# One product in place of two for the attention scores, v's bias as a row of its weight, and half of four weight splits moved to VectorE

## The chip, the cores and the metric

The kernel runs on 1 core of a Trainium2 chip. The metric is device microseconds of one execution. Before the change the median of 3 runs is 321.75 us (320.89 to 323.02).

## The reference, cut to what matters

Eight images of 3 x 256 x 256. Every image becomes 256 tokens (its rows) of width D = 256. What is computed, in short:

```python
gray  = einsum('bchw,c->bhw', x, (0.2989, 0.587, 0.114))
h     = (abs(conv3x3(gray, sx)) + abs(conv3x3(gray, sx.T))) / 2
n     = (h - mean(h)) / sqrt(var(h) + 1e-5)            # no weight and no bias behind it
q, k, v = n @ Wq.T + bq, n @ Wk.T + bk, n @ Wv.T + bv
h     = h + softmax(q @ k.T) @ v                       # within groups of 16 tokens, no scaling
n2    = layernorm(h)                                   # again without weight and bias
top 2 of 8 experts by softmax(n2 @ Wg.T), their weights made to sum to 1
out   = h + sum over the two experts of weight * ((a * sigmoid(b)) @ Wo.T + bo),
        where a, b = halves of n2 @ W1[e].T + b1[e]    # W1[e] is 1024 x 256
```

The rows of a normalised n sum to zero, since nothing is multiplied in or added behind the normalisation.

## The kernel before, in words

The kernel has three stages. The **front** (0 to about 145 us) does everything up to the choice of experts, image by image. The **expert stage** (about 157 to 267 us) runs 39 tiles of 128 rows that were scattered to HBM by expert, and the **last stage** (267 to 320 us) adds the two rows of each token and multiplies with Wo. The change touches the front alone, but for one wait ahead of the expert stage.

The front is a software pipeline of 11 steps, written out by hand for each engine: in step s the convolution of image s is done, the attention projections of image s-1 (`live(s - 1)`), the softmax product of image s-2, the gating of image s-3 and the scatter of image s-4. Each engine runs its own list in program order and meets the others at semaphores. The order within a step is:

- **TensorE**: `conv(s, 0)` (nine products and one with the halo rows, which waits for `halo_moved`), the transposes of `xn1` of image s-1 (L1154), `xn2_transpose(s-3)` (L1131, waits for `xn2_made`), `rank(s-4)` (L1139 and L1141), the transposes of `probs` (L1169), `conv(s, 1)`, `gate`, `attend` (L1122), then for image s-1 the products for q and k (`project`, L1103, 24 records), v (L1192, 12 records) and the scores (L1203).
- **ScalarE**: the high part of `xT` (L492), `probsT` (L499), the copy of `xn2T` (L471), `split_high` of one or two chunks of W1 (L457), `gray_high` of image s+1 (L453, waits for the convolution of image s), q and k with their biases out of PSUM (L519), the exponential of the gate (L524), `normalise` twice (L463: `xn1` of image s, `xn2` of image s-2) and the exponentials of the softmax (L542).
- **VectorE**: `gray_rest` of image s+1 (L773, L774), `topk_places` of image s-4 (L894 to L897), the low part of `xT` (L911), `edge_sum` (L825, waits for the convolution), `gray_low` (L779), the statistics of both norms (L807, L815) with the residual between them (L934), the top-k, the masked scores (L960) and v with its bias (L968).
- **GpSimd**: `scatter(s-4)` (four indirect DMAs, L659, waits for `places_made`), `inverse_deviation` of the first norm and of the second (L641 to L648, four small instructions each), `set_tokens`, then `split_low` of one or two chunks (L630, four pieces of 128 x 256 per chunk).
- **SyncE** issues the transfers: the residual, the next image, six halo rows of image s+1 (`halo`, L365, waits for `gray_split`), the next chunks of W1 (L352).

W1 is 16 chunks of 128 x 1024. `SPLIT_AT` says which chunks are split in which step: two each in steps 0 to 3, then one each in steps 4 to 9, and the last two in step 10. Matrices that need the accuracy are held as a high part in fp32r and a low part (the rest), and a product with both takes three terms (`three`), 12 products where a plain fp32r one would take 4; a plain fp32 product is recorded as two.

The image step that matters below can be read from the ranks: the rank of image s-4 stands on TensorE in step s directly behind the transposes of `xn2` of image s-3.

Before step 0 the weights of q, k and v are loaded to `stage_qkv` on SyncE's queue and split by ScalarE (L484) and VectorE (L803); the biases are loaded on ScalarE's queue behind `gray_high(0)`.

## Time and profile before

| | |
|---|---|
| median of 3 runs | 321.75 us (320.89 to 323.02) |
| the profiled execution's own time | 321.79 us |
| its span in the profile | 320.0 us |
| TensorE, busy share of the span | 83% |
| VectorE | 72% |
| GpSimd | 58% |
| ScalarE | 41% |
| front, to the rank of the last image | 143.9 us |
| expert stage, first to last product | 159.25 to 266.4 us |

The span is the time from the first to the last instruction of the record; the execution's own time is 1.8 us longer. The share of an engine is an average over three stages with different limits. In the timeline a row gives start, duration, engine, line, operation, output and input, the number of instructions merged into it, and in brackets the idle time before it with what ended it.

### The profile page before, as it was taken

What the parts mean: (1) busy time and instruction counts of PE and PEld (TensorE: products, weight loads), DVE (VectorE), ACT (ScalarE), POOL (GpSimd) and SP (SyncE); (2) the same over time, 40 slices, a digit from 0 to 9 for tenths busy, and PEclk for the clock granted to TensorE, in tenths of its full rate; (3) what the DMA queues carried; (4) which work ended last, traced back from release to release, by engine and by line L of the source; (5) the groups of instructions that cost most, each with busy time, mean ns of one, the idle gap of its engine ahead of it and who ended that gap; (6) DMA issues with size and microseconds to landing.
All of it is one profiled execution on the core that took longest, in us unless ns stands there. A gap on an engine that the chain in (4) does not pass through costs nothing.

```text
span 320.0 us, 6559 instructions
## 1 busy us (share of the span) xinstructions
PE 266.3 (83%) x1507; PEld 226.3 (71%) x1508; DVE 229.3 (72%) x658; ACT 130.9 (41%) x269; POOL 184.9 (58%) x276
## 2 busy tenths in 40 slices
PE   0376999998999988330299999999999999869996
PEld 0244988987889878230188887877878788559996
DVE  4934575987688576536158888888888988858894
ACT  1322758654674574340022332332332333246661
POOL 0006669698788788878413233233277777788820
PEclk9997999999999999955589999999999999969999
DMA  6665475265442661798224544564544443399922
GB/s 198 179 249 163 184 247 158 76 218 172 148 133 77 226 198 66 216 363 293 89 69 133 172 140 142 179 198 148 174 139 148 148 164 132 137 374 383 402 84 70
DMA packets 32884, 57.51 MB, mean 180 GB/s; under 512 B 4766, under 2 KB 23982, under 8 KB 32622
## 3 DMA queue, kind: packets, MB, share of 16 engines
q1 hardware_dynamic: 24256, 39.76, 38.9%
q0 software_dynamic: 4656, 14.46, 12.0%
q10 hardware_dynamic: 3950, 3.04, 3.0%
q8 instruction: 8, 0.13, 0.2%
q14 instruction: 14, 0.11, 0.1%
HBM read 38.45 MB, written 20.63 MB: 185 GB/s over the span
## 4 chain that ended last, share of the span: by engine, by line
PE 61%; POOL 12%; DMA 8%; DVE 7%; issue 5%; SPq 4%; ACT 2%; DVEq 0%; ACTq 0%; POOLq 0%
PE bank L1234 31%; PE both L1266 8%; PE both L1094 6%; POOL rows_in L659 5%; PE bank L1103 4%; PE both L1219 3%; POOL w_lo L630 2%; PE bank L1258 2%; SPq L365 2%; PE bank L1192 2%; POOL rstd L645 2%; DMA w_raw<-w1T 2%; DMA pair<-by_token 1%; DMA work<-consts 1%; DMA rows_in<-pads 1%
## 5 line engine op out<-in xcount | busy, mean ns | idle before, releaser
L1234 PE MATMUL bank<-w_hi,xT 128*128 x312 | 107.4, 409 | 1.4 <-DVE xT L1013 1.4
L1234 PEld LDWEIGHTS bank<-w_hi,xT 128*128 128x128 f32 x312 | 59.2, 190 | 14.9 <-issue 2.1
L1234 PE MATMUL bank<-w_lo,xT 128*128 x156 | 62.2, 399 | 0.0
L563 ACT ACTIVATE e_b<-e_b 128x512 f32<-128x512 f32 x39 | 24.7, 633 | 84.5 <-DVE e_b L1021 84.5
L1094 PE MATMUL both<-gray_r,front_w 128*128 128x512 f32 x144 | 42.3, 444 | 15.3 <-DVE gray_r L779 15.3
L630 POOL TENSOR_TENSOR w_lo<-w_raw,w_hi 128x256 fp32r<-128x256 f32 x64 | 48.7, 793 | 0.0
L1094 PEld LDWEIGHTS both<-gray_r,front_w 128*128 128x128 f32 x144 | 29.3, 212 | 21.6 <-issue 12.8
L710 POOL DMA_INDIRECT by_token<-e_a,work x20 | 19.5, 977 | 38.2 <-DVE work L1011 37.2
L710 POOL DMA_INDIRECT by_token<-work x19 | 18.6, 976 | 27.4 <-DVE work L1011 25.6
L1021 DVE TENSOR_TENSOR e_b<-bank,b_all 128x512 f32<-128x512 f32 x39 | 26.9, 691 | 9.8 <-issue 5.2
L1234 PEld LDWEIGHTS bank<-w_lo,xT 128*128 128x128 f32 x156 | 29.9, 192 | 5.4
L659 POOL DMA_INDIRECT rows_in<-work,place_i x24 | 24.0, 1001 | 9.9 <-issue 6.0
L1219 PE MATMUL both<-cst,e_in 128*128 128x128 f32 x78 | 15.1, 280 | 13.1 <-DMA e_in<-rows_in 13.1
L1103 PE MATMUL bank<-xT,front_w 128*128 128x256 f32 x192 | 25.2, 287 | 0.0
L701 POOL TENSOR_SCALAR cst<-bo_all,wsum 128x128 f32<-128x128 f32 x32 | 23.4, 730 | 2.6
L1103 PEld LDWEIGHTS bank<-xT,front_w 128*128 128x128 f32 x192 | 23.8, 188 | 0.4
L1219 PEld LDWEIGHTS both<-cst,e_in 128*128 128x128 f32 x78 | 11.0, 143 | 18.3 <-issue 13.2
L641 POOL TENSOR_SCALAR vare<-mv 128x2 f32<-128x2 f32 x16 | 3.8, 240 | 34.0 <-DVE mv L815 33.1
L558 ACT ACTIVATE xT<-both 128x256 fp32r<-128x256 f32 x39 | 14.3, 368 | 15.8 <-PE both L1219 15.8
L825 DVE TENSOR_REDUCE work<-both 128x256 f32<-128x512 f32 x16 | 10.3, 686 | 13.8 <-PE both L1097 13.8
L705 POOL TENSOR_TENSOR work<-work,cst 128x128 f32<-128x128 f32 x32 | 18.6, 580 | 2.7
L457 ACT ACTIVATE w_hi<-w_raw 128x1024 fp32r<-128x1024 f32 x16 | 16.5, 1056 | 6.2 <-DMA w_raw<-w1T 6.2
(147 smaller groups left out, 511.6 us busy)
## 6 DMA issues: line engine op xcount, KB each, us to landing
w_raw<-w1T SPq DMA_DIRECT2D x16, 512.0 KB, 4.3
pair<-by_token SPq DMA_DIRECT2D x16, 512.0 KB, 6.1
shared<-x SPq DMA_DIRECT2D x8, 768.0 KB, 6.9
e_in<-rows_in SPq DMA_DIRECT2D x38, 129.0 KB, 2.1
b_all<-b SPq DMA_DIRECT2D x8, 512.0 KB, 9.2
resid<-work SPq DMA_DIRECT2D x8, 256.0 KB, 3.8
work<-resid SPq DMA_DIRECT2D x16, 128.0 KB, 2.4
out<-result ACTq DMA_DIRECT2D x16, 128.0 KB, 2.6
```

Source lines behind the costliest of these rows:

```text
L563: act.activation(e_b[:, p], e_b[:, p], ACT.Tanh, scale=0.5).then_inc(S["e_sig_made"], 1)
L630: last = pool.tensor_tensor(w1_lo[:, cols], w1_raw_all[:, cols], w1_hi[:, cols].bitcast(F32), ALU.subtract)
L659: pool.indirect_dma_start(rows_in, bass.IndirectOffsetOnAxis(ap=place_i[:, 2 * u + t, k:k + 1], axis=0), xn2[u % NX][:, t, :], None).then_ ...
L701: pool.tensor_scalar(bias_part, bo_all[:, half * P:(half + 1) * P], wsum[:, t:t + 1], None, ALU.mult)\
L705: pool.tensor_tensor(row, row, bias_part, ALU.add).then_inc(S["c_biased"], 1)
L710: pool.indirect_dma_start(by_token, bass.IndirectOffsetOnAxis(ap=e_row[:, j:j + 1], axis=0), e_a[j % 4], None).then_inc(e_stored[j % 4], 16)
L1021: dve.tensor_tensor(e_b[:, p], ps_b[p][:, :], b1_all[:, ds(off + H, H)], ALU.add).then_inc(S["e_b_made"], 1)
L1094: pe.matmul(dst, band[:, g, 3 * k + dx, :], (gray_hi, gray_lo)[f][:, :, dx:dx + SIZE], start=(n == 0), stop=False)
L1103: last = pe.matmul(ps[:, m * SIZE:(m + 1) * SIZE], wqkv[w][:, g, k, m * P:(m + 1) * P], xT_f[:, f, k, :], start=(n == 0), stop=(n == 3 * K ...
L1219: last = pe.transpose(ps_et[p][:, k * P:(k + 1) * P], e_in[:, p, k * P:(k + 1) * P], ident)
L1234: last = pe.matmul(ps[:, :], xT_e[:, p, g, k, :], (w1_hi, w1_lo)[f][:, ds(off + k * 2 * H + col, H)], start=(n == 0), stop=(n == 3 * KD - 1))
L1266: last = pe.matmul(ps_y[p][:, 0:D], sumT[p][:, g, k, :], wo_h[:, f, k, :], start=(n == 0), stop=(n == 3 * KH - 1))
```

## The change

1. **One matrix for the scores.** The softmax of q k^T does not change if a term that is the same for all keys is added, and the rows of n sum to zero. The kernel takes the last column of Wq off the others and writes bq in its place (the same for Wk and bk), so that with a 1 as the last element of n each row gives q and k with their biases, and makes M of the two matrices once: four fp32 products of 128 x 256 in step 0, split into a high and a low part by ScalarE and VectorE. In the steps the scores are t = n M (12 records, `project_scores`) times n itself, whose transpose ScalarE copies whole out of PSUM (`xT_whole`). The 24 records of q and k are gone, and so are the four ScalarE instructions of L519: one copy of 128 x 512 with scale -1 makes `tT`.
2. **v's bias as a row.** The row of Wv's transpose that belongs to the last element is taken off all the others and bv put in its place. VectorE's addition L968 is gone; ScalarE copies v out of PSUM behind the exponential of the gate.
3. **Last element.** `normalise` of the first norm writes 255 of 256 columns; the last one stays 1.
4. **Half of four low parts.** For chunks 8 to 11 (steps 4 to 7 of GpSimd) GpSimd makes two of four pieces; VectorE makes the other half (128 x 512) in the next step, between the reciprocal and `edge_sum`. The expert stage waits for all four.
5. **Loads.** wv comes in three pieces and bv as a fourth on SyncE's queue, ahead of image 1; a row of wv spread over all partitions and both small biases go to the head of ScalarE's queue. VectorE waits for all nine loads behind its work on the halo weights.
6. `xn2_transpose` has a PSUM bank of its own and waits for `xn2T_made` instead of `k_made`.

```diff
@@ scalar, in the setup
+        act.dma_start(wv_base[:, :], wvT[D - 1].partition_broadcast(P)).then_inc(S["qkv_in"], 16)
+            act.dma_start(bqk[:, 0:KD], bq.rearrange("(k p) -> p k", p=P)).then_inc(S["qkv_in"], 16)
+            act.dma_start(bqk[:, KD:2 * KD], bk.rearrange("(k p) -> p k", p=P)).then_inc(S["qkv_in"], 16)
...
-        act.wait_ge(S["qkv_in"], 48)
-        for w in range(3):
-            act.activation(wqkv[w][:, 0], stage_qkv[:, w], ACT.Copy).then_inc(S["qkv_hi"], 1)
+        act.wait_ge(S["wv_based"], 2)
+        act.activation(wv[:, 0], stage_qkv[:, 2], ACT.Copy).then_inc(S["wv_hi"], 1)
@@ scalar, step s, behind xn2T_copy and ahead of split_high and gray_high
+            if live(s - 1):
+                if s >= 2:
+                    act.wait_ge(S["s_done"], s - 1)
+                act.wait_ge(S["xT_split"], s)
+                act.activation(xT_whole, ps_xT[:, :].rearrange("p (k n) -> p k n", k=KD), ACT.Copy).then_inc(S["xT_made"], 1)
             for c in SPLIT_AT[s]:
                 split_high(c)
             if live(s + 1):
                 gray_high(s + 1)
+            if s == 0:
+                act.wait_ge(S["m_done"], 1)
+                act.activation(scores_w[:, 0], ps_t[:, :].rearrange("p (k e) -> p k e", k=KD), ACT.Copy).then_inc(S["m_hi"], 1)
             if live(s - 1):
                 u = s - 1
-                for n, (done, made, ps, dst) in enumerate((("q_done", "q_made", ps_q, qT), ("k_done", "k_made", ps_k, kT))):
-                    act.wait_ge(S[done], u + 1)
...
+                act.wait_ge(S["t_done"], u + 1)
+                act.activation(tT, ps_t[:, :].rearrange("p (k n) -> p k n", k=KD), ACT.Copy, scale=-1.0).then_inc(S["t_made"], 1)
...
+            if live(s - 1):
+                u = s - 1
+                act.wait_ge(S["v_done"], u + 1)
+                if u >= 1:
+                    act.wait_ge(S["pv_done"], u)
+                act.activation(v_sb, ps_v[:, :].rearrange("p (t e) -> p t e", t=2), ACT.Copy).then_inc(S["v_made"], 1)
@@ gpsimd
+    SHARED = (8, 9, 10, 11)
-            for n in range(PIECES):
+            for n in range(PIECES // 2 if c in SHARED else PIECES):
@@ vector, setup
+        dve.wait_ge(S["qkv_in"], 16 * 9)
+        step(dve.tensor_tensor(stage_qk[:, :, 0:D - 1], stage_qk[:, :, 0:D - 1],
+                               stage_qk[:, :, D - 1:D].broadcast_to([P, 2 * KD, D - 1]), ALU.subtract))
+        dve.tensor_copy(stage_qk[:, :, D - 1], bqk[:, :]).then_inc(S["qk_based"], 1)
+        dve.tensor_tensor(stage_qkv[:, 2, 0], stage_qkv[:, 2, 0], wv_base[:, :], ALU.subtract).then_inc(S["wv_based"], 1)
...
+        dve.wait_ge(S["wv_hi"], 1)
+        dve.tensor_tensor(wv[:, 1], stage_qkv[:, 2], wv[:, 0].bitcast(F32), ALU.subtract).then_inc(S["wv_split"], 1)
@@ vector, step s, behind the reciprocal and ahead of edge_sum
+            if s >= 1 and s <= IMAGES and SPLIT_AT[s - 1][0] in SHARED:
+                c = SPLIT_AT[s - 1][0]
+                dve.wait_ge(S["w1_hi_made"], c + 1)
+                cols = slice((2 * c + 1) * H, (2 * c + 2) * H)
+                dve.tensor_tensor(w1_lo[:, cols], w1_raw_all[:, cols], w1_hi[:, cols].bitcast(F32), ALU.subtract)\
+                   .then_inc(S["w1_lo_shared"], 1)
@@ vector, end of step s
-                dve.wait_ge(S["v_done"], u + 1)
...
-                dve.tensor_tensor(v_sb, ps_v[:, :].rearrange("p (t e) -> p t e", t=2),
-                                  bv_all[:, :].unsqueeze(1).broadcast_to([P, 2, D]), ALU.add).then_inc(S["v_made"], 1)
+            if s == 0:
+                dve.wait_ge(S["m_hi"], 1)
+                dve.tensor_tensor(scores_w[:, 1], ps_t[:, :].rearrange("p (k e) -> p k e", k=KD),
+                                  scores_w[:, 0].bitcast(F32), ALU.subtract).then_inc(S["m_split"], 1)
@@ tensor, step 0 behind conv(0, 1)
+                pe.wait_ge(S["qk_based"], 1)
+                for m in range(KD):
+                    for k in range(KD):
+                        last = pe.matmul(ps_t[:, m * D:(m + 1) * D], stage_qkv[:, 0, k, m * P:(m + 1) * P], stage_qkv[:, 1, k, :],
+                                         start=(k == 0), stop=(k == KD - 1))
@@ tensor, step s
-                project(u, 0, ps_q, "q_done")
...
-                project(u, 1, ps_k, "k_done")
+                project_scores(u)
...
-                        last = pe.matmul(ps_s[:, t * P:(t + 1) * P], qT[:, m, t * P:(t + 1) * P],
-                                         kT[:, m, t * P:(t + 1) * P], start=(m == 0), stop=(m == KD - 1))
+                        last = pe.matmul(ps_s[:, t * P:(t + 1) * P], tT[:, m, t * P:(t + 1) * P],
+                                         xT_whole[:, m, t * P:(t + 1) * P], start=(m == 0), stop=(m == KD - 1))
```

## Rows read from the trace of the kernel before

**Rows 1.** Busy time by stretch: us, then busy and count of PE, PEld, DVE, ACT, POOL; clock, DMA share, GB/s.
```profile
96.60:109.30 12.70, 12.70 (x91) 11.62 (x89) 8.66 (x42) 7.79 (x18) 10.01 (x18) 1.00 0.50 167
```
**Rows 2.** Timeline of TensorE in the front: projection of q and k, then stall and ranks.
```profile
57.61 3.19 PE L1103 MATMUL bank<-xT,front_w 128*128 128x256 f32 x24
...
80.31 0.66 PE L1131 MATMUL bank<-cst,xn 128*128 128x128 f32 x4 [1.74 <-ACT xn L463]
80.81 0.17 PE L1139 MATMUL bank<-hit,before 128*128 128x16 bf16 x1
...
106.54 0.17 PE L1139 MATMUL bank<-hit,before 128*128 128x16 bf16 x1
...
118.21 0.17 PE L1139 MATMUL bank<-hit,before 128*128 128x16 bf16 x1
```
**Rows 3.** Timeline of GpSimd from step 3 to the last norm.
```profile
63.19 6.50 POOL L630 TENSOR_TENSOR w_lo<-w_raw,w_hi 128x256 fp32r<-128x256 f32 x8
...
77.73 1.13 POOL L645 TENSOR_TENSOR rstd<-vare,neg_half 128x2 f32<-128x2 f32 x1
...
79.22 2.78 POOL L630 TENSOR_TENSOR w_lo<-w_raw,w_hi 128x256 fp32r<-128x256 f32 x4
...
108.21 1.10 POOL L659 DMA_INDIRECT rows_in<-work,place_i  x1 [1.17 <-DVE place_i L897]
...
115.47 0.71 POOL L645 TENSOR_TENSOR rstd<-vare,neg_half 128x2 f32<-128x2 f32 x1
...
134.75 0.24 POOL L641 TENSOR_SCALAR vare<-mv 128x2 f32<-128x2 f32 x1
```
**Rows 4.** Timeline of SyncE: halo issues of steps 0, 1 and 2.
```profile
25.22 4.06 SPq L365 DMA_DIRECT2D halo<-gray_r  x6
...
35.69 4.06 SPq L365 DMA_DIRECT2D halo<-gray_r  x6
...
46.37 4.08 SPq L365 DMA_DIRECT2D halo<-gray_r  x6
```
**Rows 5.** Timeline of TensorE: the halo products of steps 1, 2 and 3.
```profile
30.49 0.48 PE L1097 MATMUL both<-halo 128*128 128x512 f32 x1 [1.40 <-DMA halo<-gray_r]
...
40.95 0.47 PE L1097 MATMUL both<-halo 128*128 128x512 f32 x1
...
52.38 0.40 PE L1097 MATMUL both<-halo 128*128 128x512 f32 x1
```
**Rows 6.** Timeline of ScalarE in steps 1 and 3.
```profile
31.93 2.00 ACT L457 ACTIVATE w_hi<-w_raw 128x1024 fp32r<-128x1024 f32 x2
33.84 0.63 ACT L453 ACTIVATE gray_r<-shared 128x512 fp32r<-128x512 f32 x1
...
54.19 0.59 ACT L471 ACTIVATE work<-bank 128x512 f32<-128x512 f32 x1
```
**Rows 7.** Timeline of VectorE: setup, low part of xT, gray images, places.
```profile
23.12 1.29 DVE L825 TENSOR_REDUCE work<-both 128x256 f32<-128x512 f32 x2 [5.23 <-PE both L1097]
...
32.07 0.69 DVE L911 TENSOR_TENSOR xT<-bank,xT 128x512 fp32r<-128x512 f32 x1 [2.48 <-ACT xT L492]
...
65.21 1.11 DVE L774 SCALAR_TENSOR_TENSOR shared<-shared 128x512 f32<-128x512 f32 x1
...
107.23 0.16 DVE L897 SCALAR_TENSOR_TENSOR place_i<-best_f,place_f 128x4 int32<-128x4 f32 x1
...
118.89 0.44 DVE L897 SCALAR_TENSOR_TENSOR place_i<-best_f,place_f 128x4 int32<-128x4 f32 x1
```
**Rows 8.** Timeline of TensorE: the wait of step 1, and two plain fp32 products of `attend`.
```profile
25.25 3.84 PE L1094 MATMUL both<-gray_r,front_w 128*128 128x512 f32 x9 [2.16 <-DVE gray_r L779]
...
84.51 1.11 PE L1122 MATMUL bank<-work,soft 128*128 128x256 f32 x4
```
**Rows 9.** Transfers of the setup: kilobytes each, us from issue to landing.
```profile
work<-wvT SPq DMA_DIRECT2D x1, 256.0 KB, 8.2
bqk<-bq ACTq DMA_DIRECT2D x1, 1.0 KB, 2.7
```

More of the change, by code:

```diff
@@ L163, in _build @@
     xn2T = work[:, 3080:3592].rearrange("p (k n) -> p k n", k=KD)
-    qT = work[:, 3592:4104].rearrange("p (k n) -> p k n", k=KD)
-    kT = work[:, 4104:4616].rearrange("p (k n) -> p k n", k=KD)
+    tT = work[:, 3592:4104].rearrange("p (k n) -> p k n", k=KD)
+    xT_whole = work[:, 4104:4616].rearrange("p (k n) -> p k n", k=KD)
     v_sb = work[:, 4616:5128].rearrange("p (t w) -> p t w", t=2)
@@ L170, in _build @@
     stage_qkv = work[:, 3592:3592 + 3 * KD * D].rearrange("p (w k e) -> p w k e", w=3, k=KD)
+    stage_qk = work[:, 3592:3592 + 2 * KD * D].rearrange("p (w d) -> p w d", w=2 * KD)
     htap = soft[0:HALO, 0:24].rearrange("p (n f) -> p n f", f=6)
@@ L335, in _ @@
         load_image(0)
-        sp.dma_start(stage_qkv[:, 0], wqT.rearrange("(k p) e -> p k e", p=P)).then_inc(S["qkv_in"], 16)
-        sp.dma_start(stage_qkv[:, 1], wkT.rearrange("(k p) e -> p k e", p=P)).then_inc(S["qkv_in"], 16)
-        sp.dma_start(stage_qkv[:, 2], wvT.rearrange("(k p) e -> p k e", p=P)).then_inc(S["qkv_in"], 16)
+        sp.dma_start(stage_qkv[:, 0], wq.rearrange("(k p) d -> p k d", p=P)).then_inc(S["qkv_in"], 16)
+        sp.dma_start(stage_qkv[:, 1], wk.rearrange("(k p) d -> p k d", p=P)).then_inc(S["qkv_in"], 16)
+        for k, lo, hi in ((0, 0, P), (1, 0, P - 16), (1, P - 16, P - 1)):
+            sp.dma_start(stage_qkv[lo:hi, 2, k], wvT[k * P + lo:k * P + hi, :]).then_inc(S["qkv_in"], 16)
+        sp.dma_start(stage_qkv[P - 1:P, 2, 1], bv.unsqueeze(0)).then_inc(S["qkv_in"], 16)
         load_image(1)
@@ L462, in normalise @@
             for t in range(2):
-                last = act.activation(dst[:, t, 0:D], rows[:, t, :], ACT.Identity, bias=shift_by[:, norm, t:t + 1],
+                cols = slice(0, D - 1 if norm == 0 else D)
+                last = act.activation(dst[:, t, cols], rows[:, t, cols], ACT.Identity, bias=shift_by[:, norm, t:t + 1],
                                       scale=rstd[:, norm, t:t + 1])
@@ L471, in xn2T_copy @@
             act.activation(xn2T, ps_xn2T[:, :].rearrange("p (k n) -> p k n", k=KD), ACT.Copy).then_inc(S["xn2T_made"], 1)
+        act.dma_start(wv_base[:, :], wvT[D - 1].partition_broadcast(P)).then_inc(S["qkv_in"], 16)
+        with nc.allow_non_contiguous_dma(reason="256 values each"):
+            act.dma_start(bqk[:, 0:KD], bq.rearrange("(k p) -> p k", p=P)).then_inc(S["qkv_in"], 16)
+            act.dma_start(bqk[:, KD:2 * KD], bk.rearrange("(k p) -> p k", p=P)).then_inc(S["qkv_in"], 16)
         act.wait_ge(S["bands_made"], 6)
@@ L798, in _ @@
         dve.tensor_copy(before[:, :], early[:, 2 * P:3 * P]).then_inc(S["before_made"], 1)
-        for w in range(3):
-            dve.wait_ge(S["qkv_hi"], w + 1)
-            dve.tensor_tensor(wqkv[w][:, 1], stage_qkv[:, w], wqkv[w][:, 0].bitcast(F32), ALU.subtract)\
-               .then_inc(S["qkv_split"], 1)
+        dve.wait_ge(S["qkv_in"], 16 * 9)
[3 more added lines that the diff above has]
+        dve.tensor_tensor(stage_qkv[:, 2, 0], stage_qkv[:, 2, 0], wv_base[:, :], ALU.subtract).then_inc(S["wv_based"], 1)
+        dve.tensor_tensor(stage_qkv[0:P - 1, 2, 1], stage_qkv[0:P - 1, 2, 1], wv_base[0:P - 1], ALU.subtract)\
+           .then_inc(S["wv_based"], 1)
+        dve.wait_ge(S["wv_hi"], 1)
+        dve.tensor_tensor(wv[:, 1], stage_qkv[:, 2], wv[:, 0].bitcast(F32), ALU.subtract).then_inc(S["wv_split"], 1)
         def sums(norm, rows, t):
@@ L1127, in xn2_transpose @@
             pe.wait_ge(S["xn2_made"], u + 1)
-            pe.wait_ge(S["k_made"], KD * min(u + 2, IMAGES))
+            if u >= 1:
+                pe.wait_ge(S["xn2T_made"], u)
             for k in range(KD):
@@ L1153, in _ @@
                     pe.wait_ge(S["xT_split"], u)
+                else:
+                    pe.wait_ge(S["ones_set"], 1)
                 for k in range(KD):
@@ L1172, in _ @@
                 conv(s, 1)
+            if s == 0:
+                pe.wait_ge(S["qk_based"], 1)
[3 more added lines that the diff above has]
+                                         start=(k == 0), stop=(k == KD - 1))
+                last.then_inc(S["m_done"], 1)
             order = ((gate, s - 3), (attend, s - 2)) if live(s) else ((attend, s - 2), (gate, s - 3))
```

66 lines of the change are left out of this document (25 added, 41 removed).

## The prediction

> **What bounds the kernel now.** I read first the stretches of the page and then the timeline of each engine. In image steps 6 and 7 TensorE is busy in all of its 12.70 us, GpSimd in 10.01 and VectorE in 8.66 [rows 1]; read by shares alone, whatever leaves TensorE is gained. The rows of GpSimd say less. TensorE stood still for 1.74 us in step 5 for the second norm [rows 2]: GpSimd made eight pieces of low parts in one go (6.50 us [rows 3]), and the scatter and the two norms stood behind them. From the rank of step 7 (106.54) to that of step 8 (118.21) no convolution is left for TensorE, and the distance is still 11.67 us [rows 2]. Its parts: the places on VectorE until the scatter starts at 108.21, 1.67 us; four indirect DMAs and two norms to the end of the second `rstd` at 116.18 [rows 3], 7.97 us; then the last small instruction, `normalise` on ScalarE and the transposes, 2.03 us. This is a **loop**: the rank stands behind the transposes of xn2, xn2 needs the norm, the norm stands behind the scatter on GpSimd, and the scatter needs the places of the rank before. TensorE's own round is 12.7, the loop's 11.7, so the loop is hidden by 1.0 us and no more.
>
> **TensorE's saving.** 24 records of q and k take 3.19 us from start to modelled end [rows 2]; 12 of them go, and as neighbours overlap I take 1.5 us for each of eight images, 12 us in all. TensorE's round would be 11.2. The scores stay as they are.
>
> **Steps 5 to 8.** The round becomes the loop's 11.7, not 11.2: 1.0 us for each step where TensorE bounded it. The removed pieces don't shorten the loop: GpSimd makes them behind both norms, and then waits for the places (1.17 us idle before 108.21 [rows 3]). Half of 2.78 us [rows 3] makes that wait longer by 1.4 us. The one thing in the loop that they touch is `place_i`, 0.44 us beside GpSimd's pieces and 0.16 beside none [rows 7]. VectorE's new half, 128x512, I price at 0.69 us, as the same operation has it [rows 7]. It stands ahead of `edge_sum`, where VectorE waits for the convolution in any case, and costs nothing; if that wait were gone it would be 0.69 us in each of four steps. v's addition leaves VectorE and becomes a ScalarE copy behind the gate's exponential: it ends before the first norm is there, so nothing is gained or lost; without that cover it is 0.59 [rows 6] ahead of `normalise`.
>
> **Steps 1 to 3.** Here the halo rows are the limit. From SyncE's first issue to its last are 3.4 us (six in 4.06, each 0.63), and TensorE's halo product of step 1 starts 5.27 us after the first issue (25.22 to 30.49) [rows 4, 5]. For step 2 that is 35.69 + 5.27 = 40.96, and the product started at 40.95: halo and TensorE are level, so TensorE's saving is worth nothing there. ScalarE now does worse. The whole copy of xT stands ahead of the splits and waits for the low part, which ends at 32.76 [rows 7]; with 0.59 for the copy [rows 6] the splits start at 33.3 instead of 31.93, and `gray_high` at 35.2 instead of 33.84. The low part of the gray image then starts at 35.8 and ends at 36.5; SyncE started at 35.69. **Loss 0.8 us** at step 2. In step 3 the halo would be there at 46.37 + 5.27 = 51.64, TensorE took it at 52.38: 0.74 of slack. The same delay is 0.6 there (the copy waits again), so the step can give back 0.1: still 0.7 late. In step 4 the copy of xn2T already covers the wait for the low part, so the copy costs its own 0.5 against the 0.3 that VectorE had in hand behind `gray_high`: another 0.2. So GpSimd's eight pieces, at 63.19 [rows 3], start 0.9 later, and the chain behind them (pieces, scatter, two norms, rank at 80.81) has nothing that the change shortens.
>
> **Setup.** Four plain fp32 products of 128x256 cost twice the two of `attend`: 2.2 us at most at full clock [rows 8], 4.4 at half. Between the images TensorE waits 2.16 us for the gray image [rows 8] and 1.40 for the halo [rows 5], 3.56 together; the price lies between nothing and 0.8. I take nothing, as the cover holds 2.2 whole and most of 4.4. VectorE's preparation (1.3 + 0.2 + 0.35 + 0.35, ScalarE 0.6, then 0.7; scaled from 0.69 and 0.59 for 512 columns [rows 6, 7]) is 2.3 us more than the three low parts that it replaces and has the 5.23 us idle before 23.12 as cover [rows 7]. The last of the three weights took 8.2 us to land [rows 9], which with its issue at 3.3 is 11.5; three more issues of 0.6 make that some 13, and VectorE comes to them behind the halo weights at 14.4.
>
> **The sum.** Rank of step 5: 80.81 + 0.9 = 81.7. Three loops of 11.67 lead to 116.7. In step 6 two things are added: the gray image of step 7, one part of which takes 1.11 us beside GpSimd's pieces [rows 7], now starts right behind the masked scores and holds the places by 0.3; and one scatter DMA was 0.15 slower in step 5. Rank of step 8: 117.1, before 118.21 [rows 2]: 1.1 us gained. `place_i` is 0.16 instead of 0.44 behind it: 0.3. From there to the second norm of the last image (134.75 [rows 3]) GpSimd scatters, norms and splits nearly without a gap, and beyond it nothing is changed. Total 1.4. The profiled execution took 321.79 us, level with the median of 321.75: **320.4 us**.
>
> **A rule against the trace.** GpSimd's pieces and VectorE's work disturb each other here: the gray image's part is 1.11 us beside the pieces, `place_i` 0.44 instead of 0.16 [rows 7], and `rstd` 1.13 instead of 0.71 where a gray image ran beside it [rows 3]. The Trainium skill says in "SBUF — State Buffer", section "Who interferes with whom", that a VectorE instruction with two inputs in SBUF contends with a GpSimd instruction that reads SBUF; by that rule the trace agrees, and VectorE's new halves would hurt if they met GpSimd's. They meet the scatter instead, so the sum stays 320.4 with it or without it.
>
> **The rivals.**
> *TensorE's 12 us are gained whole* (310 us): the loop would have to be shorter than 11.2 once TensorE is lighter. Against it stands the distance 106.54 to 118.21. Chance 0.04.
> *The copy of xT costs nothing in steps 1 to 3*, if the halo lands earlier than in step 1 or the splits don't wait: 0.9 for the loss, and up to 1.5 that steps 3 and 4 then give; 318.0 us. For it: only one halo wait is in the trace. Chance 0.16.
> *Gray images fall on GpSimd's norms.* Without v's addition a gray image starts 0.6 us earlier, 0.4 behind the end of the second norm. If it comes on it, each of the two norms costs 0.4 (1.13 against 0.71 [rows 3]), in three steps: 2.4 us, 322.8 us. Chance 0.13.
> *Slower: the wait for nine loads.* Nothing waited for the biases before; now VectorE, and with it the gray image of step 1, stands behind the last of nine loads, two of them of single words (2.7 us each in a quiet queue [rows 9]) at a time when image 0, the weights and image 1 all come in. From the end of that wait to the end of gray image 1 I count 4.9 us, and ScalarE wants it at 23.8: loads that land after 18.9 us cost their lateness in full. At 24, the setup ends 5.1 later: 325.5 us. Against it: the largest of these loads took 8.2 us. Chance 0.07.
> My forecast keeps 0.60.
>
> **The range.** It reaches down to the copy that costs nothing, with 0.4 for a run's spread, 317.6, and up past the gray images with the 0.8 of the setup products at half, 323.3. Left out are the full gain, the late loads and the rims of the others, 0.2 together. A change under 1% (3.2 us) is what a measurement of this kernel can't tell from none. Faster by more: 0.04 + two thirds of 0.16, 0.15. Slower by more: 0.07 and a rim of the others, 0.09. Within: 0.76.
>
> **What would show each step.** Ranks at 81.7, 93.5, 105.5 and 117.1 us, so a distance of 11.7 to 12 in steps 5 to 8, with TensorE waiting for xn2 or probs in each; GpSimd idle for over 2 us before the scatters of steps 5 to 7; TensorE waiting for the halo in steps 2 and 3; `gray_high` of step 1 at 35.2; VectorE's halves at 0.69 us, with idle time before `edge_sum` behind them; the four setup products over before 27 us. I am wrong if the ranks stand 11.2 apart, if the rank of step 5 comes before 80.8, or if the first `edge_sum` starts after 23.2.

## The result, and the profile after

The changed kernel takes **326.89 us** in the median of 4 executions (326.25 to 331.88), the kernel before 322.15 (320.89 to 323.02) beside it: a ratio of 1.0144, 95% interval 1.0093 to 1.0195. One of the four, 331.88 us, is left out of the ratio as a disturbed one. The time is 4.7 us longer where 1.4 less was forecast, and lies outside the range. The profiled execution took 327.40 us with a span of 325.6, before 321.79 with 320.0.

From the page of the changed kernel: busy time of the engines, the granted TensorE clock in 40 slices, and the shares of the chain that ended last.

```profile
PE 264.0 (81%) x1419; PEld 221.4 (68%) x1420; DVE 229.1 (70%) x658; ACT 130.6 (40%) x259; POOL 180.4 (55%) x268
...
PEclk9998999999599995755559999999999999989999
...
PE 52%; POOL 11%; DVE 11%; DMA 8%; issue 7%; SPq 5%; ACT 4%; DVEq 0%; ACTq 0%; POOLq 0%
```

TensorE's share of the chain that ended last fell from 61% to 52%. Look at the clock. Before, the slices read `9997999999999999955589...`: full but for a 7 in slice 4 (24 to 32 us, the nine products of 3.84 us [rows 8]) and the gap ahead of the expert stage. Now there is a 5 in slice 11 (81 to 90 us) and a 5 and a 7 where image 7 leaves the front (from 122 us): half speed, 1.2 of 2.4 GHz, in the middle of the front. The timeline of TensorE in the changed kernel (start, duration, what is done, in brackets the idle time before it) shows what stood ahead of each:

```profile
25.05 2.36 PE L1113 MATMUL both<-gray_r,front_w 128*128 128x512 f32 x9 [1.77 <-DVE gray_r L790]
30.32 0.47 PE L1116 MATMUL both<-halo 128*128 128x512 f32 x1 [2.91 <-DMA halo<-gray_r]
...
31.27 3.64 PE L1113 MATMUL both<-gray_r,front_w 128*128 128x512 f32 x9
...
53.79 0.47 PE L1116 MATMUL both<-halo 128*128 128x512 f32 x1 [1.31 <-DMA halo<-gray_r]
...
81.59 0.87 PE L1179 MATMUL bank<-cst,shared 128*128 128x128 f32 x4 [2.96 <-ACT shared L468]
83.20 1.11 PE L1152 MATMUL bank<-cst,xn 128*128 128x128 f32 x4 [0.74 <-ACT xn L468]
84.11 0.22 PE L1160 MATMUL bank<-hit,before 128*128 128x16 bf16 x1
...
84.53 4.19 PE L1113 MATMUL both<-gray_r,front_w 128*128 128x512 f32 x9
...
97.68 0.17 PE L1160 MATMUL bank<-hit,before 128*128 128x16 bf16 x1
...
110.09 0.17 PE L1160 MATMUL bank<-hit,before 128*128 128x16 bf16 x1
...
119.93 0.66 PE L1179 MATMUL bank<-cst,shared 128*128 128x128 f32 x4 [1.31 <-ACT shared L468]
121.62 0.66 PE L1152 MATMUL bank<-cst,xn 128*128 128x128 f32 x4 [1.03 <-ACT xn L468]
122.11 0.17 PE L1160 MATMUL bank<-hit,before 128*128 128x16 bf16 x1
...
126.73 2.91 PE L1122 MATMUL bank<-xT,front_w 128*128 128x256 f32 x12
...
132.96 0.17 PE L1160 MATMUL bank<-hit,before 128*128 128x16 bf16 x1 [1.83 <-issue]
```

Nine convolution products take 2.36 us at full clock; at 31.27 they take 3.64 and at 84.53 4.19. The 12 projections take 1.58 to 1.77 elsewhere and 2.91 at 126.73. Ahead of each slow place TensorE had waited: 2.91 us, 2.96 and 0.74, 1.31 and 1.03 (and 0.47 at 123.30). The windows of the same kernel (us, busy and count of PE, PEld, DVE, ACT, POOL; granted clock, DMA share, GB/s) tie them together:

```profile
78.60:81.60 3.00, 0.04 (x2) 0.01 (x1) 0.85 (x2) 1.09 (x2) 2.61 (x6) 1.00 0.94 316
81.60:84.50 2.90, 2.16 (x12) 1.69 (x13) 0.10 (x1) 2.34 (x7) 1.84 (x5) 0.55 0.79 272
84.50:88.00 3.50, 3.50 (x10) 2.82 (x9) 1.69 (x6) 2.33 (x4) 1.88 (x2) 0.50 0.09 32
...
124.00:129.00 5.00, 5.00 (x22) 4.73 (x21) 3.01 (x17) 1.19 (x2) 4.07 (x4) 0.50 0.23 83
129.00:133.00 4.00, 2.17 (x18) 1.99 (x16) 2.42 (x9) 2.28 (x5) 3.72 (x9) 0.92 0.16 41
```

In the first TensorE is idle and the clock still granted whole; in the next one it has fallen (0.55), and in 84.50 to 88.00 and 124 to 129 it is at the lower level while TensorE works without a pause. From 129 on it is back (0.92). The Trainium skill says in "TensorE: Matmul & The Clock Gate", section "What's actually happening", that the throttled state is the default and that activity releases it; the trace agrees, with 0.50 in the windows behind the waits.

The other rows that matter are GpSimd's (first fence) and those of VectorE, ScalarE and SyncE (second), timelines of the changed kernel:

```profile
51.57 0.69 POOL L652 TENSOR_SCALAR neg_mean<-mv 128x2 f32<-128x2 f32 x1
52.35 1.13 POOL L655 TENSOR_TENSOR rstd<-vare,neg_half 128x2 f32<-128x2 f32 x1
...
65.73 6.54 POOL L640 TENSOR_TENSOR w_lo<-w_raw,w_hi 128x256 fp32r<-128x256 f32 x8
...
78.93 1.15 POOL L655 TENSOR_TENSOR rstd<-vare,neg_half 128x2 f32<-128x2 f32 x1
...
123.77 1.43 POOL L669 DMA_INDIRECT rows_in<-work,place_i  x1 [1.92 <-DVE place_i L913]
...
130.75 2.77 POOL L640 TENSOR_TENSOR w_lo<-w_raw,w_hi 128x256 fp32r<-128x256 f32 x4
```
```profile
35.40 0.62 ACT L457 ACTIVATE gray_r<-shared 128x512 fp32r<-128x512 f32 x1
...
37.09 4.06 SPq L369 DMA_DIRECT2D halo<-gray_r  x6
...
85.59 0.67 DVE L936 TENSOR_TENSOR w_lo<-w_raw,w_hi 128x512 fp32r<-128x512 f32 x1
...
96.03 1.27 DVE L784 SCALAR_TENSOR_TENSOR shared<-shared 128x512 f32<-128x512 f32 x1
...
130.78 0.72 DVE L888 TENSOR_TENSOR hit<-chosen_all 128x16 bf16<-128x16 bf16 x1
...
131.60 0.58 DVE L893 TENSOR_TENSOR earlier<-earlier,hit 128x8 bf16<-128x8 bf16 x1
```

**The account by ranks**, against [rows 2] and the ranks not shown there (66.12, 93.82, 126.42, 143.86):

| | before | after | lost so far |
|---|---|---|---|
| rank of step 4 | 66.12 | 67.33 | 1.2 |
| rank of step 5 | 80.81 | 84.11 | 3.3 |
| rank of step 6 | 93.82 | 97.68 | 3.9 |
| rank of step 8 | 118.21 | 122.11 | 3.9 |
| rank of step 9 | 126.42 | 132.96 | 6.5 |
| last rank | 143.86 | 149.56 | 5.7 |
| first expert transposes | 157.21 | 163.13 | 5.9 |

So 3.3 us are lost by step 5, 0.6 in steps 5 to 7, 2.6 in step 8; behind the front the kernels take the same (162.8 before, 162.5 after). Up to step 5 three delays add: the slow convolution and the later halo (SyncE starts at 37.09, before at 35.69 [rows 4]) 1.4; the norms of step 2, where a gray image falls on `neg_mean` and `rstd` (0.69 and 1.13 instead of 0.22 and 0.71), 0.9; the copy of xT 0.2 more. GpSimd's eight pieces so start at 65.73 instead of 63.19 [rows 3]. The last 0.8: the first indirect DMA 1.46 instead of 1.22 us, the transposes of xn2 at half clock 0.4, and little else; the collision at 78.93 was there before too, one norm later [rows 3].

The 2.6 of step 8 have two parts. 1.2 are products at half clock, less what the removed projections give: VectorE gets the gate's exponentials 8.30 us behind the rank of step 8 (at 130.41), before 7.06. The other 1.4 aren't TensorE's. The top-k of VectorE now falls on GpSimd's pieces at 130.75, and its small instructions take 0.72 and 0.58 us where before, clear of the pieces, they took 0.17 and 0.16; TensorE waits 1.83 us for them at 132.96 instead of 0.75. Both parts go when the waits of step 8 are filled (e12_fill_8: `hit` 0.17, wait 0.51), so the collision follows from the delay in this kernel; no run changes it by itself.

### The profile page after: what moved, and what is told of

Its sections match the earlier page's. It is cut to its first block, busy times and chain, and to the rows that moved or that the text cites. A ratio compares the mean times of both kernels' runs of the same rounds, so it can differ in the third digit from the quotient of the medians.

```text
span 325.6 us, 6364 instructions
## 1 busy us (share of the span) xinstructions
PE 264.0 (81%) x1419; PEld 221.4 (68%) x1420; DVE 229.1 (70%) x658; ACT 130.6 (40%) x259; POOL 180.4 (55%) x268
## 3 DMA queue, kind: packets, MB, share of 16 engines
q0 software_dynamic: 4656, 14.46, 11.7%
q10 hardware_dynamic: 3950, 3.04, 3.2%
## 4 chain that ended last, share of the span: by engine, by line
PE 52%; POOL 11%; DVE 11%; DMA 8%; issue 7%; SPq 5%; ACT 4%; DVEq 0%; ACTq 0%; POOLq 0%
PE bank L1263 31%; PE both L1296 8%; POOL rows_in L669 4%; SPq L369 3%; PE both L1248 3%; PE bank L1288 2%; POOL rstd L655 2%; PE both L1113 2%; POOL w_lo L640 2%; DMA pair<-by_token 2%; DVE soft L823 1%; DMA w_raw<-w1T 1%; DMA rows_in<-pads 1%; DMA work<-consts 1%; DVE gray_r L790 1%
## 5 line engine op out<-in xcount | busy, mean ns | idle before, releaser
L640 POOL TENSOR_TENSOR w_lo<-w_raw,w_hi 128x256 fp32r<-128x256 f32 x56 | 41.2, 768 | 0.0
L1040 DVE TENSOR_TENSOR e_b<-bank,b_all 128x512 f32<-128x512 f32 x39 | 26.9, 690 | 11.2 <-issue 7.0
L669 POOL DMA_INDIRECT rows_in<-work,place_i x24 | 25.3, 1056 | 13.1 <-DVE place_i L913 7.2
L1248 PEld LDWEIGHTS both<-cst,e_in 128*128 128x128 f32 x78 | 11.2, 145 | 18.7 <-issue 13.6
L1044 DVE TENSOR_TENSOR e_a<-bank,b_all 128x512 f32<-128x512 f32 x20 | 13.8, 688 | 3.9 <-PE bank L1263 3.2
L1044 DVE TENSOR_TENSOR work<-bank,b_all 128x512 f32<-128x512 f32 x19 | 13.1, 690 | 4.7 <-PE bank L1263 4.3
```

What stands on the lines that cost most here:

```text
L640: last = pool.tensor_tensor(w1_lo[:, cols], w1_raw_all[:, cols], w1_hi[:, cols].bitcast(F32), ALU.subtract)
L669: pool.indirect_dma_start(rows_in, bass.IndirectOffsetOnAxis(ap=place_i[:, 2 * u + t, k:k + 1], axis=0), xn2[u % NX][:, t, :], None).then_ ...
L1040: dve.tensor_tensor(e_b[:, p], ps_b[p][:, :], b1_all[:, ds(off + H, H)], ALU.add).then_inc(S["e_b_made"], 1)
L1044: dve.tensor_tensor(e_a[b], ps_a[p][:, :], b1_all[:, ds(off, H)], ALU.add).then_inc(S["e_a_read"], 1)
L1248: last = pe.transpose(ps_et[p][:, k * P:(k + 1) * P], e_in[:, p, k * P:(k + 1) * P], ident)
```

## The experiments

Theories: **clock** (TensorE made lighter waits longer, and the work behind the waits runs at 1.2 GHz), **copy** (ScalarE's copy of xT ahead of the splits), **halves** (VectorE's low parts beside the scatter), **loop** (rank, places, scatter, two norms, rank: bounds steps 5 to 8). Each was run in rounds beside the kernel before; "expert" is the start of the first expert transposes in the profiled execution, whose own time can be 2 us from the median (e2_noshare 323.62, e5_twice 322.57, e3_copy_late 326.02).

| run | median us | ratio, 95% interval | expert |
|---|---|---|---|
| changed kernel | 326.89 | 1.0144 [1.0093, 1.0195] | 163.13 |
| e1_fill | 323.19 | 1.0050 [1.0019, 1.0080] | 158.72 |
| e5_twice | 324.61 | 1.0071 [1.0035, 1.0108] | 158.08 |
| e12_fill_8 | 323.61 | 1.0081 [1.0040, 1.0122] | 159.06 |
| e11_fill_1 | 328.04 | 1.0208 [1.0120, 1.0295] | 160.92 |
| e3_copy_late | 324.21 | 1.0101 [1.0046, 1.0156] | 159.63 |
| e7_fill_copy | 320.71 | 0.9948 [0.9917, 0.9980] | 156.68 |
| e15_fill_5_8_copy | 322.68 | 1.0006 [0.9974, 1.0038] | 157.40 |
| e2_noshare | 325.75 | 1.0146 [1.0102, 1.0190] | 157.83 |
| e8_fill_copy_noshare | 321.19 | 0.9962 [0.9940, 0.9983] | 156.25 |
| e6_before_share | 323.59 | 1.0047 [1.0016, 1.0077] | 156.93 |
| e4_gray_late | 325.01 | 1.0122 [1.0077, 1.0167] | 159.43 |
| e9_scatter_late | 324.41 | 1.0078 [1.0049, 1.0106] | 159.95 |
| e10_copy_scatter_late | 323.08 | 1.0031 [1.0004, 1.0059] | 158.07 |
| e13_order | 319.77 | 0.9916 [0.9879, 0.9953] | 154.55 |
| e14_order_fill | **318.00** | 0.9891 [0.9842, 0.9939] | 152.06 |
| e16_before_order | 323.96 | 1.0060 [1.0025, 1.0095] | 158.85 |

The median of the kernel before beside them was 321.67 to 322.25 us, and that of the changed kernel rests on four executions. Differences below are of medians. By the ratios some are smaller: 3.0 instead of 3.7 us for e1_fill, 2.0 instead of 3.3 for e12_fill_8, 1.4 instead of 2.7 for e3_copy_late. The intervals stand apart for the changed kernel against e1_fill, e1_fill against e7_fill_copy and e16_before_order against e13_order; those of e3_copy_late, e5_twice and e12_fill_8 overlap that of the changed kernel.

### Filling TensorE's waits

**e1_fill** makes products twice or three times right ahead of the waits, into the same PSUM and with the same result:

```diff
# shortened
+            if (u, k) in ((1, 0), (5, 0)):
+                for n, (g, f, dx) in enumerate(three(range(3))):
+                    pe.matmul(dst, band[:, g, 3 * k + dx, :], ...)   # the nine once more
-                for k in range(KD):                                  # transposes of the last image
+                for k in (range(KD) if live(s) else 3 * list(range(KD))):
-                for t in range(2):                                   # scores of the last image
+                for t in (2 if s == IMAGES - 1 else 1) * [0, 1]:
```

> The changed kernel with more work for TensorE and nothing else: the nine products of the first convolution half of images 1 and 5 are made twice, the scores of image 6 twice, and the transposes of image 7 three times, all in stretches where TensorE waits in the changed kernel (2.9 us, 3.0 us, 1.3 and 1.0 us). Theory A, the granted clock: the waits let the clock fall to half behind them, and the slow stretches (3.64 and 4.19 us for nine products instead of 2.36, 2.91 us for 12 projections instead of 1.77) cost 1.3 + 2.3 + 2.6 us. Filled, the clock stays up and the time falls by 4 to 6 us, to 321 to 323. Theory B, waits and ports on the other engines: the clock is only a mark of the waits, the time stays at 326 to 327 or rises by up to 1 us.

323.19 us: 3.7 less than the changed kernel, with more work and nothing else altered; each of its nine executions is faster than all four of the changed kernel. Its nine products of (5, 1) take 2.36, and from the rank of step 8 to that of step 9 are 6.55 us instead of 10.85. One slow place is left, products of (2, 1) with 3.08 us behind a halo wait of 2.22. **e5_twice** makes all 12 projections of every image twice, so that TensorE is as heavy as before:

```diff
-            for m in range(KD):
+            for m in 2 * list(range(KD)):      # project_scores
```

> The changed kernel with the 12 projections of every image made twice, so that TensorE has as many products as before the change (24 for each image) and all else is as changed. Theory A, the granted clock: the added 1.5 us per image lie where TensorE would wait anyway or keep its clock up; the long waits of steps 5 and 8 shrink as before the change; 322 to 325, faster than the changed kernel although it does more work. Theory B, waits and ports alone: TensorE's own round gets 1.5 us longer in every step and is at best hidden; 327 to 331.

324.61 us, 2.3 less than the changed kernel, though 96 of its products add nothing. The added work of the other engines is still there, so it isn't what costs these 2.3 us; the waits of the lighter TensorE are, though the two intervals overlap a little (1.0108 and 1.0093).

**e12_fill_8** has the filling of steps 7 and 8 alone, **e11_fill_1** that of image 1 alone:

> The changed kernel with the filling of steps 7 and 8 alone (scores of image 6 twice, transposes of image 7 three times). Theory A: projections of step 8 at full clock, the rank of step 9 comes 2.2 us earlier behind that of step 8 (8.5 us or less instead of 10.85), 2 us less than the changed kernel, 324.5 to 325. Theory B: no change.

> The changed kernel with the filling of image 1 alone. Theory A: conv(1, 1) at full clock, 1.3 us; nothing behind it changes, so the falls at steps 5 and 8 stay: 325.3 to 325.8, that is 1.1 to 1.6 us less than the changed kernel. Theory B: no change.

Step 8 alone brings 3.3 us by the medians, where 2 were expected: 6.56 us between the ranks of steps 8 and 9. In its profiled execution the rank of step 7 is at 108.08, already 2.0 earlier than in the changed kernel, though the code is the same up to there: products of (5, 1) took 3.04 us and not 4.19. That part isn't the filling's. Image 1 alone **missed**: 328.04 us, no gain at all. Its own place went as forecast (halo wait 0.78, nine products of (1, 1) 2.37, rank of step 5 at 82.08), but products of (2, 1) took 3.73 and of (5, 1) 3.90, two of four executions, at a mean clock of 0.906, took 329.6 and 329.8, and in the profiled one two slices of the last stage stand at 0.7 and 0.8 of full clock where the changed kernel has 0.8 and 0.9. In other company the same filling is worth something: **e15_fill_5_8_copy** is e7_fill_copy (below) without it.

> e7_fill_copy (320.7) without the filling of image 1. If that filling is worth its 1.3 us, 322.0; if, as e11 suggests, it is worth nothing, 320.7.

322.68 against 320.71: 2.0 us (intervals that just touch, 0.9974 and 0.9980). Where a slow stretch falls once one wait is closed couldn't be foreseen here: in e2_noshare and e9_scatter_late, whose code for step 1 is that of the changed kernel, products of (1, 1) took 2.35 and 2.36 us behind halo waits of 2.88 and 2.91, and those of (2, 1) were slow (3.84 and 3.79). Only with the waits of steps 1, 5 and 8 closed and the copy late did every slice of the clock up to 126 us read 9 (e7_fill_copy, e8_fill_copy_noshare, e14_order_fill).

### The copy of xT

**e3_copy_late** moves the copy behind `gray_high`; **e7_fill_copy** has this and the filling of e1_fill:

```diff
# shortened: "xT_whole copy" stands for the activation and its two waits
-            xT_whole copy                       # ahead of split_high
             for c in SPLIT_AT[s]:
                 split_high(c)
             if live(s + 1):
                 gray_high(s + 1)
+            xT_whole copy
```

> The changed kernel with ScalarE's whole copy of xT moved behind the splits and the high part of the gray image. Theory A: halo rows come 0.8 us earlier in step 2 and 0.6 in step 3, but the clock still falls at step 1; the long wait of step 5 starts earlier and is as long. 1 to 1.5 us less, 325.5. Theory B: the copy's place is a main cause, 2 us or more less. If the copy had no part in it, no change; then gray_high of step 1 starts no earlier than 35.4 us.

> The filling of e1_fill and the late copy of e3_copy_late together. If clock and the copy's place are two separate causes, their gains add: 3.5 and 2.4 us less than the changed kernel, 320.5 to 321.5. If the late copy only gained because it let the clock fall less, the sum is that of the filling alone, 323.

The copy moved alone gives 2.7 us (324.21, intervals that overlap), on top of filling 2.5 (323.19 to 320.71, intervals apart), and both together 6.2, so the two add to within 0.2. In step 1 they don't add, they stand side by side: `gray_high` starts at 35.40 in the changed kernel, at 34.96 with filling alone, where the copy and the splits hold it, at 34.90 with the copy late alone, where it waits 1.45 us for the slow products of (1, 1), and at 33.50 with both. Timeline of TensorE in e7_fill_copy:

```profile
30.15 0.47 PE L1119 MATMUL both<-halo 128*128 128x512 f32 x1 [0.79 <-DMA halo<-gray_r]
...
30.82 2.36 PE L1116 MATMUL both<-gray_r,front_w 128*128 128x512 f32 x9
...
81.50 2.36 PE L1116 MATMUL both<-gray_r,front_w 128*128 128x512 f32 x9
```

### The halves on VectorE

**e2_noshare** takes them from the changed kernel, **e8_fill_copy_noshare** from e7_fill_copy, and **e6_before_share** puts them alone into the kernel before:

```diff
-    SHARED = (8, 9, 10, 11)
+    SHARED = ()
```

> The changed kernel with the halves of chunks 8 to 11 back on GpSimd. Theory A: nothing in the loop of the ranks depends on them, within 0.5 us of the changed kernel. Theory B: the first indirect DMA of each scatter takes 1.10 us again instead of 1.42, because VectorE's half no longer runs beside it, 0.3 us in each of four steps, so 1.3 us less; on the other side places beside GpSimd's pieces cost 0.3 more again in two or three steps. 325.5 to 327.5 in both, and the row of the indirect DMA tells them apart.

> e7_fill_copy with the halves back on GpSimd. The indirect DMA (0.3 us less) and the places beside GpSimd's pieces (0.3 us more) cancel, so within 0.6 us of e7_fill_copy. If the sharing costs by itself, as 325.75 against 326.9 without the filling hints, 0.7 to 1.2 us less.

> The kernel before the change with nothing but the halves of chunks 8 to 11 moved to VectorE. Both theories: TensorE is busy in steps 5 to 7, so what it does there is hidden; 321 to 322.5. If the first indirect DMA at 1.42 us beside VectorE's half reaches the end, up to 1 us more.

e2_noshare takes 325.75 us, which isn't to be told from 326.89; e8_fill_copy_noshare is 0.5 slower than its partner, less than the intervals can part. The steps say why the halves are an exchange. Timeline of GpSimd and of VectorE in e2_noshare:

```profile
108.73 1.11 POOL L669 DMA_INDIRECT rows_in<-work,place_i  x1 [0.84 <-DVE place_i L913]
```
```profile
107.44 0.47 DVE L913 SCALAR_TENSOR_TENSOR place_i<-best_f,place_f 128x4 int32<-128x4 f32 x1
```

Without the halves `place_i` takes 0.47 us beside GpSimd's pieces and the first indirect DMA 1.11; with them 0.16 and 1.42 to 1.44. Either way the ranks of steps 7 and 8 stand 12.0 apart (106.75 and 118.75 here). e6_before_share **missed** (321 to 322.5 expected, 323.59 measured). In the profiled execution (323.49) its front is no later than before, 156.93 against 157.21; the loss lies behind it. Windows of the kernel before (first) and of e6_before_share:

```profile
157.00:165.00 8.00, 6.84 (x24) 5.38 (x25) 2.90 (x7) 1.78 (x4) 0.00 (x0) 0.67 0.13 35
```
```profile
157.00:165.00 8.00, 7.05 (x20) 5.35 (x21) 2.12 (x6) 1.50 (x4) 0.00 (x0) 0.52 0.14 33
...
290.00:300.00 10.00, 9.95 (x80) 9.53 (x80) 8.08 (x14) 6.05 (x11) 8.83 (x14) 0.95 1.01 399
```

The expert stage begins at half clock in both, and in e6_before_share stays there longer: 20 products in the window instead of 24. In the last stage (290 to 300 us) its clock is 0.95, in the kernel before 1.00. Over all profiles of this study the time from the first expert transposes to the end varies from 162.3 to 164.8 us with code that is the same there. That is no part of a change, and it hides effects of 1 us. What sets it off in e6_before_share, and whether its other nine executions lose in the same place, stays open: one was profiled.

### The gray image behind the halves

> The changed kernel with the gray image of s+1 made by VectorE behind the low part of xT and ahead of edge_sum, instead of first in step s. Theory A: the two norms of step 2 and step 4 run without a neighbour (0.71 us for rstd instead of 1.13 to 1.15), which shortens GpSimd's chain by 0.85 us in each, and TensorE's waits with it, perhaps below the length at which the clock falls: 1.5 to 4 us less. Theory B: the same 1.7 us and no more, with 1 us given back where the gray image now meets a scatter or holds edge_sum: 325 to 326.5.

```diff
# shortened
-            if live(s + 1): gray_rest(s + 1)     # ahead of topk_places
             ...                                  # places, low part of xT, half of w1
+            if live(s + 1): gray_rest(s + 1)     # ahead of edge_sum
```

325.01 us, against 326.89. The norms of steps 2 and 4 are spared (`rstd` 0.71 to 0.73 in all), but in step 2 the gray image (1.21 and 0.69 us) now stands in front of `edge_sum`, which had 1.16 us of waiting: the halo product of step 3 is at 55.42, in the changed kernel at 53.79. Most of that lateness is older, from step 1, where products of (1, 0) and (1, 1) took 3.45 and 4.19 us. What the placement does by itself isn't settled by one profile.

### Cutting the loop

If the scatter stands behind the pieces on GpSimd, the norms no longer wait for the places. **e9_scatter_late** does that, and behind step 7 it puts the scatters of images 4 and 5 behind a norm and its pieces too (not shown); **e10_copy_scatter_late** has this and the copy late:

```diff
# shortened
-            if live(s - 4):
-                scatter(s - 4)
             inverse_deviation(0, s, ...)         # and the second norm, tokens
             for c in SPLIT_AT[s]:
                 split_low(c)
+            if live(s - 4):
+                scatter(s - 4)
```

> The changed kernel with one thing in GpSimd's order changed: in each step the two norms and the pieces come first and the scatter of image s-4 last, so that no norm stands behind a scatter. The loop of rank, scatter, norms and transposes is cut. If that loop is what holds steps 5 to 8 and makes TensorE wait 3 us in step 5 (and the clock fall there and in step 8), the ranks from step 5 on stand 11.2 to 11.7 us apart instead of 12.0 to 13.6, the rank of step 5 comes 3 us or more earlier, and the time falls by 5 to 8 us to 319 to 322. If the loop is not the cause, the norms come no earlier and the time stays at 326 to 327; if the scatters pile up behind the last image, at most 3 us are gained.

> e9_scatter_late with ScalarE's copy of xT behind the high part of the gray image too. Copy and loop touch different steps, so their gains should add: 2 us less than e9_scatter_late, 317 to 320, below both kernels. The wait for the halo of step 1 is still there, so one stretch at half clock remains.

e9_scatter_late takes 324.41 us, 2.5 less than the changed kernel and not the 5 to 8 of the loop alone; it is what was expected if the scatters pile up behind the last image. e10_copy_scatter_late **missed** (317 to 320 expected, 323.08 measured). The loop is gone: from step 5 to step 8 the ranks of e10_copy_scatter_late stand 11.73, 11.74 and 11.61 us apart, and that of step 8 is at 113.66, 8.5 earlier than in the changed kernel. But the tail gave it back. Timelines of GpSimd and of TensorE in e10_copy_scatter_late:

```profile
133.56 0.19 POOL L678 COPY work<-cst 128x2 f32<-128x2 f32 x1 [3.65 <-DMA rows_in<-work,place_i]
```
```profile
134.68 1.11 PE L1152 MATMUL bank<-cst,work 128*128 128x128 f32 x4 [8.87 <-ACT work L468]
```

xn2 of image 7 takes the buffer of image 4, whose scatter had only just been issued; the write waits 3.65 us for it to land and TensorE 8.87. **e13_order** scatters image 4 before the pieces of chunk 12 and image 5 right behind the last norm, **e14_order_fill** adds the filling of image 1 and of steps 7 and 8, and **e16_before_order** is the kernel before with GpSimd's order of e13_order alone:

> e10_copy_scatter_late with the end of GpSimd's list set right: scatter of image 4 ahead of the pieces of chunk 12, scatter of image 5 directly behind the norm of image 7, its tokens only then. If the gain of the front was lost there, the rank of the last image comes at 136 to 138 us instead of 140.6 and the time is 318 to 320.5. If GpSimd's sheer amount of work holds the end, nothing changes: 323.

> e13_order with the filling of image 1 and of steps 7 and 8. If the one stretch at half clock left in step 1 still reaches the end, 1.3 us less than e13_order; if the halo rows of step 2 hide it, the same within 0.5 us.

> The kernel before the change, with GpSimd's order of e13_order alone. TensorE bounds it with a round of 12.7 us; only its wait of 1.74 us in step 5 and what stands behind step 8 can go: 318.5 to 321. The difference to e13_order, which has 12 products less per image, is what the saving brings with the loop cut: 1 us per step in steps 4 to 7, 3 to 4 us, if the forecast's account of TensorE holds; nothing if the end of the front is set by GpSimd's amount of work.

e13_order takes 319.77 us and e14_order_fill **318.00**, 4.25 us under the kernel before on the same chip (322.25) and the best of the study; the two aren't told apart by their intervals. The rank of the last image in e13_order came at 140.04, not at the 136 to 138 expected and hardly ahead of e10_copy_scatter_late (140.57). What came earlier is the end of the scatters: the last indirect DMA starts at 148.11 instead of 150.79, and the expert transposes 3.5 us earlier. Two ranks of e14_order_fill in the timeline of TensorE, and the window between them:

```profile
88.40 0.17 PE L1163 MATMUL bank<-hit,before 128*128 128x16 bf16 x1
...
100.14 0.17 PE L1163 MATMUL bank<-hit,before 128*128 128x16 bf16 x1
```
```profile
88.40:100.14 11.74, 11.66 (x78) 10.33 (x76) 9.12 (x43) 7.68 (x18) 9.18 (x17) 1.00 0.38 126
```

TensorE is busy in 11.66 of 11.74 us at full clock. So its own round is 11.7, not 11.2: without any loop the change saves 1.0 us for each image, not 1.5. e16_before_order **missed** (318.5 to 321 expected, 323.96 measured). Timeline of TensorE:

```profile
92.61 0.17 PE L1139 MATMUL bank<-hit,before 128*128 128x16 bf16 x1
...
105.35 0.17 PE L1139 MATMUL bank<-hit,before 128*128 128x16 bf16 x1
...
137.97 1.12 PE L1131 MATMUL bank<-cst,work 128*128 128x128 f32 x4 [7.52 <-ACT work L463]
```

Its ranks in steps 4 to 7 stand 12.73 apart, the whole round of the heavier TensorE, so the order gains little there: the rank of step 8 comes at 116.37 instead of 118.21. The tail, where TensorE now waits 7.52 us for the last xn2 instead of 5.61, costs more than that: the expert transposes start 1.6 later. Only together is there a gain: with the new order in both, the rest of the change (its copy late) brings 4.2 us, 323.96 to 319.77.

## Why the prediction was wrong

The view of what bounds the front was right where it named levels, and wrong about what a wait does.

- **The failed step: "TensorE's saving".** It was treated as work that becomes idle time and costs nothing beyond that. Behind the longer waits the clock was at half: 4.19 us for 2.36 of work in step 5, 2.9 more in step 8, and 3.64 for 2.36 in step 1, where the slow products moved from (1, 0), covered by the halo's wait, to (1, 1), which isn't. Filling the waits gave 3.7 us back (3.0 by the ratios). The price was in the page of before: nine products of 3.84 us stand behind a wait [rows 8], and I used them only to bound the setup.
- **A term mis-sized: 1.5 us for each image.** 12 records went from 3.03 (start to next start) to 1.61, which is 1.4, and some 0.4 of it came back around the rank; the round went from 12.73 to 11.74. TensorE's new round (11.74) and the forecast loop (11.67) are level, so with the loop at its forecast length the saving would have been TensorE's own 1.0 in each step.
- **The loop: right that it is there**, wrong in size: from step 5 on the ranks were forecast 11.8, 12.0 and 11.6 apart and stand 13.57 (with the half clock), 12.41 and 12.02. The sentence that failed is "They meet the scatter instead": the first indirect DMA takes 1.42 to 1.44 us beside VectorE's half and 1.10 to 1.11 without it, and 11.67 + 0.3 is the 12.0 of the last round. The shorter `place_i` pays for it only against rounds in which it took 0.44 or 0.47; in the 11.67 it stood at 0.16 already [rows 7]. The Trainium skill tells in "SBUF — State Buffer", section "Who interferes with whom", of a probe in which `tensor_tensor` didn't stall a DMA, and infers that this is so since it doesn't hold the interface that making descriptors needs. Here the issue is 0.3 longer beside one, and the measurement decides for this kernel; whether it is the descriptors or GpSimd's reading of `place_i` that is held, no run shows.
- **Gray images on the norms**, a rival at 0.13, happened in part: new in step 2 alone, as before had one in step 4 as well, at 0.9 us for the norm and not 0.4, since `neg_mean` is slowed too (0.69 for 0.22). The mechanism was right, and it is a part of the loss; its own time, 322.8, is 4 short. The same kind of collision, VectorE's top-k on GpSimd's pieces, cost 1.4 us in step 8 and stands in no rival.
- **The copy of xT**: right in place and direction, and where the clock is whole in size too: SyncE's second halo issue starts at 36.33 in e1_fill and at 35.35 in e7_fill_copy, 1.0 apart, forecast 0.8. `gray_high` at 35.40 against the forecast 35.2 is partly luck, as the slow convolution, which ends at 35.14, would have held it nearly as long. In the whole time the copy is worth 2.5 to 2.7 us, where 0.8 to 0.9 were forecast; the profiles don't divide the rest between the path and the clock.
- **The halo as the limit of steps 2 and 3: right**, TensorE waited 1.40 and 1.31 for it. GpSimd's pieces were forecast 0.9 later and came 2.5 later, as above.
- **The setup: right.** VectorE doesn't wait for the loads, the four products start at 21.39, take 1.89 us and end at 23.3, ahead of the gray image that TensorE waits for; the first `edge_sum` starts at 21.59, 1.5 earlier than before [rows 7].
- **Step 8 was costed by its 0.3 alone.** It was the largest loss of one step, 2.6 us: the loop's last round ends in two waits, the products from 123.30 to 129 run at half clock (1.2), and the top-k then meets GpSimd's pieces (1.4).
- **What could have warned.** None of the prediction's own signs of being wrong came: the ranks weren't 11.2 apart, that of step 5 wasn't before 80.8, the first `edge_sum` wasn't late. None of them looked at the clock behind a wait. And that e7_fill_copy takes 320.71, next to the forecast 320.4, confirms nothing: it lacks the copy's loss that the forecast held.

**What isn't shown.** The slow products of (1, 1) stand also in e16_before_order, whose code for TensorE is that of before (3.50 us behind a wait of 2.87, and the rank of step 4 at 67.15 instead of 66.12), so that place isn't the change's alone: in the kernel before the slow stretch fell on (1, 0), where the halo wait covered it. How much of the 3.7 us of filling lies in step 1 isn't shown either, as e11_fill_1 gained nothing and e15_fill_5_8_copy is 2.0 slower than e7_fill_copy. And clock and length go together within one kernel's executions; why one execution draws the worse pattern stays open.

## What to carry to other kernels

Before work is taken off the busiest engine, ask which of its waits become long: on TensorE a wait such as the 2.9 us here, or the three smaller ones of step 8, can cost more behind it than was saved ahead of it, so a saving is worth making together with the change that closes the wait. A loop through another engine that is a few tenths of a microsecond shorter than the busiest engine's round is not slack; cut it first (here by putting the scatter behind the norms), then look at the tail, where the same order may wait for a buffer. A change that moves 1% needs repeated executions, as stages that it doesn't touch vary by as much.

## What the runs showed of the hardware

- The granted clock fell to half behind waits of 2.91 and 2.96 us, and in step 8 behind waits of 1.31, 1.03 and 0.47 us with short work between. One length doesn't decide it: behind a wait of 2.27 us it fell in e3_copy_late (3.84 us for the nine) and didn't in e2_noshare (2.36), and behind 2.91 it didn't in e9_scatter_late (2.36).
- Products whose result is already there can make a kernel faster: those of e1_fill, 3.7 us less; 96 more in e5_twice, 2.3 us less.
- An indirect DMA's issue on GpSimd takes 1.10 us as the first of a scatter and 0.96 as a later one, and up to 1.46 beside VectorE instructions with two inputs in SBUF; GpSimd's `rstd` goes from 0.71 to 1.15, VectorE's gray part from 0.69 to 1.27 and VectorE's `hit` of 128x16 from 0.17 to 0.72 in the same way.
